# Other expert weights cast ahead, other DMA order, output weights started earlier

**Trace summary.** How to read it: one execution, slowest core, us unless ns; L and a number is a source line. 1 busy time by engine, 2 the same in 40 slices (tenths; PEclk the granted TensorE clock), 3 DMA queues, 4 the chain that set the end, 5 groups by cost and what they waited for, 6 DMA issues and landing times. The chain is left out here.

```text
span 3053.6 us, 34700 instructions; the slowest of 8 cores (2942.0 to 3053.6 us)
## 1 busy us (share of the span) xinstructions
PE 2191.3 (72%) x11706; PEld 1040.6 (34%) x11706; DVE 1141.6 (37%) x2023; ACT 856.8 (28%) x1061; POOL 906.4 (30%) x933
## 2 busy tenths in 40 slices
PE   2758888888888872680967977476656675786776
PEld 1324343444343431230433433232323332333332
DVE  4657777777777773110224411111111111111111
ACT  2535555555555551000021111111111111121111
POOL 0002121212121203000002155354545463665552
PEclk9879898989898995895988998788888888898898
DMA  7379999999999996999275699959796979777837
GB/s 189 101 131 154 156 155 162 159 158 155 162 154 163 156 153 124 174 127 134 57 250 150 128 239 185 208 82 236 122 220 139 231 153 211 159 149 133 173 53 178
DMA packets 177227, 482.63 MB, mean 158 GB/s; under 512 B 70416, under 2 KB 87184, under 8 KB 157968
## 3 DMA queue, kind: packets, MB, share of 16 engines
q0 software_dynamic: 145280, 363.65, 68.8%
q1 hardware_dynamic: 31776, 116.76, 14.8%
HBM read 1066.68 MB, written 156.83 MB: 401 GB/s over the span
## 5 line engine op out<-in xcount | busy, mean ns | idle before, releaser
L409 PE MATMUL pq<-xln,wt 128*128 128x512 bf16 x3184 | 782.2, 405 | 5.1 <-DMA wt<-w1p 2.4
L1322 PE MATMUL pd<-PD,hTm 128*128 128x512 bf16 x1320 | 364.0, 431 | 281.9 <-DMA PD<-wex,idx 129.3
L1259 PE MATMUL pgu<-PG,xTm 128*128 128x512 bf16 x2256 | 551.6, 394 | 0.1
L409 PEld LDWEIGHTS pq<-xln,wt 128*128 128x128 bf16 x3184 | 322.8, 104 | 394.4 <-issue 99.2
L1417 DVE COPY hTm<-ph 128x256 bf16<-128x256 bf16 x165 | 48.1, 292 | 794.5 <-PE ph L1270 557.8
L368 POOL TENSOR_TENSOR accq<-accq,g 128x1024 f32<-128x1024 f32 x32 | 81.0, 2532 | 839.1 <-ACT g L604 839.1
L706 DVE SCALAR_TENSOR_TENSOR acc<-raw,cw,acc 128x1024 f32<-128x1024 bf16 x192 | 246.5, 1284 | 189.7 <-ACT acc L572 175.9
L1181 POOL DMA_INDIRECT PD<-wex,idx x282 | 281.9, 1000 | 86.0 <-issue 80.2
L1259 PEld LDWEIGHTS pgu<-PG,xTm 128*128 128x128 bf16 x2256 | 221.6, 102 | 248.1 <-issue 45.4
L1322 PEld LDWEIGHTS pd<-PD,hTm 128*128 128x128 bf16 x1320 | 133.5, 107 | 455.3 <-issue 357.9
L956 PE MATMUL pm<-g_xln2f,ynb 128*128 128x512 bf16 x512 | 121.9, 402 | 152.6 <-DMA g_xln2f<-w2t 152.6
(11 more groups left out here) (205 smaller groups left out, 2441.6 us busy)
## 6 DMA issues: line engine op xcount, KB each, us to landing
wc<-wex POOLq DMA_DIRECT2D x128, 512.0 KB, 52.0
wt<-w1p POOLq DMA_DIRECT2D x66, 512.0 KB, 35.6
acsB<-acs_scr SPq DMA_DIRECT2D x32, 1024.0 KB, 17.0
xf<-xin SPq DMA_DIRECT2D x16, 1024.0 KB, 4.9
eB<-eac_scr SPq DMA_DIRECT2D x64, 256.0 KB, 11.9
wc<-wsx POOLq DMA_DIRECT2D x18, 512.0 KB, 20.6
yn_scr<-gw SPq DMA_DIRECT2D x32, 256.0 KB, 13.9
ynb<-yn_scr SPq DMA_DIRECT2D x4, 2048.0 KB, 36.9
```

Source lines behind the costliest of these rows:

```text
L409: mm = tensor.matmul(pq[q % 2][0:m, 0:b - a], w[:, kc, 0:m], xln[:, kc, a:b], start=(kc == 0), stop=(kc == KC - 1))
L1259: mm = tensor.matmul(pgu[(3 * i + j) % 2][:, :], src[:, kc, :], PG[P][:, j, 512 * kc:512 * kc + 512], start=(kc == 0), stop=(kc == KC - 1))
L1322: mm = tensor.matmul(pd[db // 2][:, (db % 2) * 512:(db % 2) * 512 + 512], hT[i % 2][:, kc, :], PD[P][:, kc, db * 512:db * 512 + 512], star ...
```

**Old kernel.**

- time, median of 3 runs: 3053.12 us (3032.55 to 3165.61)
- profiled execution, time: 3055.26 us
- profiled execution, span of the slowest core: 3053.6 us
- spans of the eight cores: 2942.0 to 3053.6 us
- granted TensorE clock of the cores: 0.855 to 0.864
- PE / PEld / DVE / ACT / POOL busy: 72 / 34 / 37 / 28 / 30%
- DMA queue of GpSimd (software_dynamic): 363.65 MB, 68.8% of 16 engines
- DMA queue of the other engines (hardware_dynamic): 116.76 MB, 14.8% of 16 engines
- HBM read / written: 1066.68 / 156.83 MB

**Task.**

```python
# mixer: HID 2048, DIN 4096, state 128, 64 heads of 64, chunks of 256
zxbcdt = layernorm(x) @ in_proj_w.T
z, xBC, dt = split(zxbcdt)
xBC = silu(causal_conv1d(xBC, conv_w, conv_b))
y = ssd(x, B, C, softplus(dt + dt_bias), -exp(A_log), D)
x = x + rmsnorm(y * silu(z)) @ out_proj_w.T
# experts: 16, top 4, inner size 768, and one shared expert for every token
h = layernorm(x)
scores = sigmoid(h @ router_w.T)
topk = top_k(scores + e_bias, 4)          # weights: scores, normalised over the 4
for e in range(16):
    g, u = split(h @ gate_up_proj[e].T)
    routed += combine[:, e] * (silu(g) * u @ down_proj[e].T)
shared = silu(h @ shared_gate_w.T) * (h @ shared_up_w.T) @ shared_down_w.T
x = x + routed + shared
```

**Change tried.** Bank 1 is no longer cast ahead, the six down chunks are: ten chunks per expert instead of eight. A tile then issues one transfer for bank 0, four each for banks 1 and 2, and one for the down weights. Sixteen casts are issued in the mixer's prologue, 124 paced by its loop as before, and 38 instead of 22 in the output projection, 24 of them paced by its tiles from the 18th on. The first two groups of output weights and the first quarter of `ynb` are loaded once the last input projection has been computed. The waits for stores at the end of the output projection move to the first users in the next stage, and the gather of token rows is issued ahead of the weight banks.

```diff
 PRECAST = [(NE, c) for c in range(18)]
 for _e in range(NE):
-    for _c in range(8):
+    for _c in (0, 1, 2, 3, 12, 13, 14, 15, 16, 17):
         PRECAST.append((_e, _c))
 NPP = 2
-NPRE = 62 * NPP
+NPRO = 16
+NPRE = NPRO + 62 * NPP
+
+def load_w2(gpsimd, din, hand, og):
+    src = din["w2t"][:, og * 512:(og + 1) * 512].rearrange("(k p) o -> p k o", p=128)
+    for i in range(4):
+        gpsimd.dma_start(out=hand["w2"][og % 2][:, 8 * i:8 * i + 8, :],
+                         in_=src[:, 8 * i:8 * i + 8, :]).then_inc(hand["s_w2"][og % 2][i], 16)
...
                 store_g(30)
+                sync.wait_ge(s_q, len(QLIST))
+                sync.wait_ge(d_gw[0], 64)
+                sync.wait_ge(d_gw[1], 64)
+                sync.dma_start(out=hand["ynb"][:, 0:8, :],
+                               in_=scr["yn"][0:1024, :].rearrange("(k p) t -> p k t", p=128)
+                               ).then_inc(hand["s_yn"][0], 16)
                 store_g(31)
...
                 gpsimd.memset(accq[:, :], 0.0).then_inc(s_ac, 1)
+                gpsimd.wait_ge(s_xn, 13)
+                for part in PRECAST[0:NPRO]:
+                    precast(gpsimd, din, wc, hand, part)
...
+                gpsimd.wait_ge(s_q, len(QLIST))
+                for og in range(2):
+                    load_w2(gpsimd, din, hand, og)
                 add_square(30)
                 add_square(31)
...
-                for i in range(4):
+                for i in range(1, 4):
                     sync.dma_start(out=ynb[:, 8 * i:8 * i + 8, :],
                                    in_=ysrc[:, 8 * i:8 * i + 8, :]).then_inc(s_yn[i], 16)
...
-                sync.wait_ge(hand["d_du"], 16)
-                sync.wait_ge(s_x2d, 128)
-                sync.wait_ge(s_xs[0], 64)
-                sync.wait_ge(s_xs[1], 64)
             B.sync(sp)
             def pool(gpsimd):
-                for og in range(4):
-                    if og >= 2:
-                        gpsimd.wait_ge(s_mm, 8 * (og - 1))
...
-                    if og == 1:
-                        for part in PRECAST[NPRE:]:
-                            precast(gpsimd, din, wc, hand, part)
-                        gpsimd.dma_start(out=hand["wrb"][:, :, :],
...
+                gpsimd.dma_start(out=hand["wrb"][:, :, :],
...
+                for og in range(2, 4):
+                    gpsimd.wait_ge(s_mm, 8 * (og - 1))
+                    load_w2(gpsimd, din, hand, og)
+                late = PRECAST[NPRE:]
+                for g in range(18, 30):
+                    gpsimd.wait_ge(s_mm, g)
+                    for part in late[2 * (g - 18):2 * (g - 17)]:
+                        precast(gpsimd, din, wc, hand, part)
+                for part in late[24:]:
+                    precast(gpsimd, din, wc, hand, part)
...
                 def load_bank(i, j):
...
-                    if j < 2:
+                    if j == 0:
                         gpsimd.indirect_dma_start(
                             out=PG[P][:, j, :], out_offset=None, in_=wc[j][:, :],
...
-                                in_offset=bass.IndirectOffsetOnAxis(ap=idx2[:, t, q:q + 1], axis=0),
+                                in_offset=bass.IndirectOffsetOnAxis(
+                                    ap=(idx3, idx2)[j - 1][:, t, q:q + 1], axis=0),
...
                 def load_down(i):
...
-                    for kc in range(6):
-                        gpsimd.indirect_dma_start(
-                            out=PD[P][:, kc, :], out_offset=None, in_=din["wex"][:, :],
-                            in_offset=bass.IndirectOffsetOnAxis(ap=idx3[:, t, kc:kc + 1], axis=0),
-                            bounds_check=r_wex, oob_is_err=False).then_inc(d_D[P], 16)
+                    gpsimd.indirect_dma_start(
+                        out=PD[P][:, :, :].rearrange("p k o -> p (k o)"), out_offset=None,
+                        in_=wc[2][:, :],
+                        in_offset=bass.IndirectOffsetOnAxis(ap=idxG[:, t:t + 1], axis=0),
+                        bounds_check=r_wc, oob_is_err=False).then_inc(d_D[P], 16)
...
                 gpsimd.wait_ge(s_ids, 1)
+                gpsimd.wait_ge(hand["d_du"], 16)
+                gpsimd.wait_ge(hand["s_x2d"], 128)
                 scatter(0)
...
                 for i in range(7, NT):
+                    if i >= 8 and i - 8 + 3 < NS:
+                        gather(i - 8 + 3)
                     if i + 2 < NT:
                         for j in range(3):
                             load_bank(i + 2, j)
-                    if i >= 8 and i - 8 + 3 < NS:
-                        gather(i - 8 + 3)
                     scatter(i)
...
             def act(scalar):
                 scalar.wait_ge(s_lg, 1)
+                scalar.wait_ge(hand["s_x2d"], 128)
+                scalar.wait_ge(hand["s_xs"][0], 64)
+                scalar.wait_ge(hand["s_xs"][1], 64)
                 scalar.activation(sc[:, :, :], lg[:, :, :], AF.Sigmoid).then_inc(s_sig, 1)
```

More of the change, by code:

```diff
@@ L372, in pool @@
                             load_w(2 + half + 2 * (i + 1))
-                        for part in PRECAST[(2 * (i - 1) + half) * NPP:(2 * i - 1 + half) * NPP]:
+                        for part in PRECAST[NPRO + (2 * (i - 1) + half) * NPP:
+                                            NPRO + (2 * i - 1 + half) * NPP]:
                             precast(gpsimd, din, wc, hand, part)
@@ L844, in out_proj_ln2 @@
     at = nc.alloc_sbuf_tensor_at
-    w2a = g_xln2f[:, :].rearrange("p (k o) -> p k o", o=512)
-    w2b_t = at("w2b", [128, 32, 512], BF16, offset=A0 + 32 * K)
-    w2 = [w2a, w2b_t[:, :, :]]
+    w2 = hand["w2"]
     xlT = g_xln2f[:, :].rearrange("p (a k t) -> p a k t", a=8, t=128)
-    ynb = at("ynb", [128, 32, TOK], BF16, offset=A0 + 64 * K)
+    ynb = hand["ynb"]
     x2sb = at("x2sb", [128, 8, D], F32, offset=A0 + 128 * K)
@@ L860, in out_proj_ln2 @@
     S = ctx.enter_context
-    s_yn = [S(nc.semaphore(f"s_yn{i}")) for i in range(4)]
-    s_w2 = [[S(nc.semaphore(f"s_w2_{b}{i}")) for i in range(4)] for b in range(2)]
+    s_yn = hand["s_yn"]
+    s_w2 = hand["s_w2"]
     s_xr = [S(nc.semaphore(f"s_xr{i}")) for i in range(2)]
@@ L870, in out_proj_ln2 @@
     s_te = S(nc.semaphore("s_te"))
-    s_xs = [S(nc.semaphore(f"s_xs{i}")) for i in range(2)]
-    s_x2d = S(nc.semaphore("s_x2d"))
+    s_xs, s_x2d = hand["s_xs"], hand["s_x2d"]
     s_v = Cnt(ctx, nc, "s_v4")
@@ L912, in sp @@
                                ).then_inc(hand["d_du"], 16)
-                sync.wait_ge(hand["d_du"], 16)
-                sync.wait_ge(s_x2d, 128)
-                sync.wait_ge(s_xs[0], 64)
-                sync.wait_ge(s_xs[1], 64)
             B.sync(sp)
             def pool(gpsimd):
-                for og in range(4):
-                    if og >= 2:
-                        gpsimd.wait_ge(s_mm, 8 * (og - 1))
[L923 to L926, removed]
-                    if og == 1:
-                        for part in PRECAST[NPRE:]:
-                            precast(gpsimd, din, wc, hand, part)
-                        gpsimd.dma_start(out=hand["wrb"][:, :, :],
-                                         in_=din["wrt"][:, :].rearrange("(k p) e -> p k e", p=128)
-                                         ).then_inc(hand["s_wr"], 16)
+                gpsimd.dma_start(out=hand["wrb"][:, :, :],
+                                 in_=din["wrt"][:, :].rearrange("(k p) e -> p k e", p=128)
+                                 ).then_inc(hand["s_wr"], 16)
+                for og in range(2, 4):
[8 more added lines that the diff above has]
+                    precast(gpsimd, din, wc, hand, part)
             B.gpsimd(pool)
@@ L1040, in experts @@
     idx2 = crt[:, 128:316].bitcast(I32).rearrange("p (t q) -> p t q", q=4)
-    idx3 = small("idx3", [128, 47, 6], I32, 1152)
+    idx3 = small("idx3", [128, 47, 4], I32, 768)
     idxt = wrbi[:, 48:96]
@@ L1215, in pool @@
                 gpsimd.wait_ge(s_idx, 1)
+                gpsimd.wait_ge(hand["s_xs"][0], 64)
+                gpsimd.wait_ge(hand["s_xs"][1], 64)
                 for s in range(3):
@@ L1247, in gate @@
                             tensor.wait_ge(hand["d_GS"][j], 16)
-                        elif j < 2:
+                        elif j == 0:
                             tensor.wait_ge(d_G[P][j], 16 * n)
@@ L1312, in down @@
                             else:
-                                tensor.wait_ge(d_D[P], 96 * nload[i])
+                                tensor.wait_ge(d_D[P], 16 * nload[i])
                             if i == 0:
@@ L1519, in order @@
                     vector.tensor_tensor(
-                        idx3[:, :, :], t16[:, 0:47, 1].unsqueeze(2).to_broadcast([128, 47, 6]),
-                        _bc(chrow[:, 12:18], 1, 47), op=ALU.add)
+                        idx3[:, :, :], t16[:, 0:47, 1].unsqueeze(2).to_broadcast([128, 47, 4]),
+                        _bc(chrow[:, 4:8], 1, 47), op=ALU.add)
                     vector.tensor_tensor(
@@ L1594, in slots @@
```

(18 more changed lines are left out.)

**Estimate beforehand.** Weight traffic was taken to bound the kernel where the change acts. From 3053 us, -35 up to the loop and -95 in it gave 2923 us, range 2840 to 3010.

**Outcome.** Slower: a run takes 1.4% more time than it did.

The changed kernel takes 3093.13 us (median of 4 runs, 3083.81 to 3138.84) against 3053.39 us before; the ratio is 1.0143, with a 95% interval of 1.0072 to 1.0214. It is slower by about 40 us. (Ratios, and means over executions, leave out those in which the cores of one die ran longer at a lower granted clock.) The profiled execution took 3091.35 us, its slowest core 3089.8 us (before 3055.26 and 3053.6 us). The slowest core is now core 7; before it was core 4.

What follows compares the result with a forecast made beforehand.

Steps and rivals of the forecast that it cites:

- The early output weights take about 45 of the 85 us wait: Output projection: first 16 MB of output weights start after the last input projection; the 85 us wait loses about 45.
- give back some 20 us: Output projection: 38 casts from its 18th tile on, beside stores and shared expert's weights, cost some 20 us.
- the removed barrier wait of 34.7 us: Before the next stage: the barrier wait of 34.7 us is removed, partly paying the late casts' 20 us.
- sum -35 us up to the loop: Up to the expert loop: early weights, late casts and removed barrier wait together give about -35 us.
- the DMA share of 0.35: Output projection: DMA engines said to be only 0.35 busy in its first 100 us.
- The loop gains 95 us: Expert loop: 60 us from down weights and 50 from token rows, some 15 given back elsewhere; gain 95 us.
- rather than 60: Expert loop: the 129.3 us wait for down weights falls by 60 us.
- rather than 50: Expert loop: the 76.5 us wait for token rows falls by 50 us, as they no longer queue behind weights.
- which was said to have slack: Expert loop: a middle gate/up bank doubles its reads, and has slack; no size of its own given.
- Down weights were to take about 20 us on the chain of waits: Expert loop: down weights, the transfer that ends last, take about 20 us on the chain instead of 34.78.
- The 16 casts in the prologue are free: Mixer's prologue: its 16 casts should be free; no time charged.
- The strongest way to the other side, 3100 us: Late casts delay shared weights and first expert's load, middle bank costs about 3 us per tile; 3100 us, no own chance.

**Why the prediction was wrong.**

The kernel became slower, at a ratio of 1.0143, because 38 casts of expert weights were issued beside the output projection's stores and the shared expert's weights, on DMA engines that had too little time left there. With those casts left out (four of the 16 experts then use another expert's cast copies) the kernel took 2922 us in the mean where the change took 3095 us on the same chip, and the expert loop began 156 us earlier in the mean.

Point by point:

- *The early output weights take about 45 of the 85 us wait.* Right in sign, by luck, and too small. The 85 us wait was not at the mixer's end but in the middle of the projection, where the third group of weights stood behind 22 casts; it went because the casts no longer stand there. The early start itself gained only 3 us on core 4: 61.2 us of waits for the first group became 41.0 us at the mixer's joint (the end of a stage, where all engines wait for each other and GpSimd is drained until its transfers, here the early weights, have landed) and 17.1 us for the mixer's result.
- *The late casts, 38 from the projection's 18th tile on where 22 ran earlier, give back some 20 us, partly paid by the removed barrier wait of 34.7 us; sum -35 us up to the loop.* This is the step that failed. The loop began 58 to 95 us later on every core. Leaving the 38 casts out brought its start forward by 156 us in the mean. The prediction took the DMA share of 0.35 in the projection as room, but that window lies 222 us behind the projection's first matmul, and only its last 60 us lie behind the end of the 18th tile, at about 1470 us. From there the free time of the DMA engines was, by the windows of before, (1 - 0.29) x 62 + (1 - 0.74) x 82 = 65 us up to the router and (1 - 0.63) x 153 = 57 us more up to the first gathered tile, 122 us in all; 38 casts by themselves needed 190 us, 5.0 us each. A store of normalised rows therefore took 42.4 us instead of 4.4 us to land, and TensorE's transposes waited 70.9 instead of 3.4 us. The barrier wait, at the projection's joint, was not removed: it grew to 101.2 us, since the joint drains GpSimd's casts. With both drains taken away the joint fell to 1.7 us, and the ratio was 0.9899, but the loop began only 37 us earlier in the mean than in a run with both drains on the same chip, for the shared expert then waited 59 us for the stores.
- *The loop gains 95 us.* In size it came on six cores (86 to 118 us), though by other terms, so partly by luck: on core 4 the wait for down weights fell by 33 us rather than 60, that for token rows went entirely (76.5 us rather than 50), and 59 us went from waits in front of the down products for which the profile names no releaser. Against this, gate/up banks now cost 72.5 us of waits where they cost none, 39.2 us of it the middle bank from f32, which was said to have slack. Down weights were to take about 20 us on the chain of waits; they stand there with 28.0 to 49.2 us, beside pieces of 46.8 to 49.9 us for the middle bank. On cores 5 and 7 the loop gained 17 and 21 us only, and core 7 sets the time. With the old loop put back into the changed kernel, the ratio was 1.0244 instead of 1.0143, on another chip.
- *The 16 casts in the prologue are free.* Nearly: on core 4 the waits for projection weights went from 2.4 to 8.2 us, and the mixer's last matmul ended 8 us later.
- *The strongest way to the other side, 3100 us: late casts hold up the shared weights and the first expert's load, and the middle bank costs about 3 us per tile.* Its first part came: the late casts held up the stores and the shared weights. Its second did not: the middle bank cost 39.2 us in the whole loop of core 4. The time came near, but a ratio of 1.0143 lies within 2%, which was given 18 chances in 100; slower by over 2% was given 7. The casts' time was not multiplied out.

On core 7 the sum is +81 us up to the loop and -21 us in it, 60 us in all (3029.6 to 3089.8 us). The core that was slowest before, core 4, gained 33 us, so the time rose by less than core 7's 60 us. Why the loops of cores 5 and 7 gained so little is settled only in part. There the waits in front of the down products for the copies of `hTm`, their input, or with no named releaser, rose from 135 to 171 us and from 107 to 207 us, where on cores 4 and 6 they fell from 152 to 81 and from 162 to 82 us. What makes these copies late is open. Which cores lag depends on the chip: on another chip, with the late casts moved behind the stores, cores 5 and 7 ran their loops in 1133 and 1130 us and cores 1 and 3 in 1273 and 1261 us, on the same inputs. So the routing of the tokens does not explain it.

**What to carry to other kernels.**

Price moved transfers before moving them: bytes at the rate of a stretch where the queues are full, set against the free DMA time of the very stretch that they go to, from their first issue on. A wait in the list has a place in time; look up where it stands before giving it to a cause. Where stages end in a joint that drains a DMA-issuing engine, transfers started early for the next stage are waited for there, and taking the drain away gains less than the joint took where the work behind it waits for the same transfers (37 us here, of one joint of some 100 us and another of 41 us).

**What the runs showed of the hardware that was not expected.**

The joint of a stage waits for GpSimd's outstanding transfers: 98 to 107 us with casts under way, 1.7 us without the drain. In the kernel before, where none are under way at the projection's end, taking the drain away changed nothing clear (ratio 1.0027). A cast of 1 MB of f32 to 512 KB of bf16 within HBM, with all eight cores casting, took 5.0 us of all 16 engines of its core, at 111 GB/s and a share of 1.00.

On the cores of one die the copy of `hTm` starts long after its transposes by the profile. These are VectorE's and TensorE's rows of a tile that loads no weights, core 0 of the changed kernel and then core 7:

```profile
2483.27 0.28 PE L1289 MATMUL ph<-g_idbf,hm 128*128 128x128 bf16 x2
2483.72 0.29 DVE L1439 COPY hTm<-ph 128x256 bf16<-128x256 bf16 x1 [1.22 <-PE ph L1289]
```

```profile
2879.61 0.27 PE L1289 MATMUL ph<-g_idbf,hm 128*128 128x128 bf16 x2 [1.22 <-DVE hm L1432]
2886.14 0.29 DVE L1439 COPY hTm<-ph 128x256 bf16<-128x256 bf16 x1 [6.79 <-remote]
```

0.45 us on core 0, 6.5 us on core 7; such a tile lasts 16.8 us on core 0 and 26.0 us on core 7, by the starts of ScalarE's output. Cores 4 to 7 show this both before and after the change (125 to 445 us of VectorE's idle time in front of this copy has a releaser named remote), cores 0 to 3 not at all. On another chip, with the late casts moved behind the stores, it was cores 0 to 3 (104 to 414 us), and cores 4 to 7 not at all. No run isolated its cause.
